# A quantised feed-forward in smaller blocks, inside an eight-core hybrid network

### What does this kernel compute?

```python
def fq_act_asym(x, qmax=255):
    xmin, xmax = jnp.minimum(x.min(), 0.0), jnp.maximum(x.max(), 0.0)
    scale = jnp.maximum((xmax - xmin) / qmax, EPS)
    zp = jnp.round(-xmin / scale)
    return (jnp.clip(jnp.round(x / scale) + zp, 0, qmax) - zp) * scale
def fq_act_sym(x, qmax=127):
    scale = jnp.maximum(jnp.abs(x).max() / qmax, EPS)
    return jnp.clip(jnp.round(x / scale), -qmax - 1, qmax) * scale
cs = 2.0 ** round_ln(max_abs_x ** 0.5 / max_abs_w1 ** 0.5)      # per channel
xq = fq_act_asym(x / cs)
h = xq @ fq_weight(w1 * cs).T + b1
h = jax.nn.gelu(h, approximate=False)
hq = fq_act_sym(h)
out = fq_act_asym(hq @ fq_weight(w2).T + b2)
t = t + out                                                      # residual
```

### What does the change do?

- The rounded rows of `w1` are signalled and turned by pairs, each pair copied to SBUF by itself. Only four of the eight small operations on the input's scale stand before its use.
- The input is rounded by blocks of 512 tokens, two by ScalarE and two by GpSimd.
- GELU and the maximum run over two banks (1,024 tokens) at once, but for the first and the last cell, in four bank pairs.
- The hidden values are rounded by blocks of 512 tokens: ScalarE three sixths, GpSimd three; ScalarE also converts two of its own to bf16.
- The output's bias, divided by the output's scale, goes into PSUM by a matmul with a row of ones. Scaling and maximum become one VectorE instruction.

```diff
-            pe.wait_ge(f_w1q, 1)
-            for kc in range(KC):
-                for j in range(NJ):
...
+            for i in range(NJ // 2):
+                pe.wait_ge(f_w1q, i + 1)
+                for kc in range(KC):
+                    for j in range(2):
+                        last = nc.tensor.transpose(ps[0:CH, 1 + i, (2 * kc + j) * P:(2 * kc + j + 1) * P],
+                                                   f_w1s[:, 2 * i + j, kc * CH:(kc + 1) * CH], ident[:, :])
+                last.then_inc(f_w1tr, 1)
...
+            for cell in range(CELLS):
+                pair, j = divmod(cell, NJ)
+                after(pe, f_gelu, gelus(cell - 3))
+                for half in range(2):
+                    nb = 2 * pair + half
+                    pe.wait_ge(f_xq_ready, nb + 1)
                     for kc in range(KC):
-                        last = nc.tensor.matmul(ps[:, j, :], f_w1t[:, kc, j * P:(j + 1) * P],
-                                                xq[:, kc, bass.ds(nb * BLK, BLK)], start=kc == 0, stop=kc == KC - 1)
+                        last = nc.tensor.matmul(ps[:, 2 * (cell % 4) + half, :], f_w1t[:, kc, j * P:(j + 1) * P],
+                                                xq[:, kc, nb * BLK:(nb + 1) * BLK], start=kc == 0, stop=kc == KC - 1)
...
+            pe.wait_ge(f_hs, 3)
             for b in range(NB):
-                pe.wait_ge(f_hq_ready, NJ * (1 + 2 * b // NB))
+                pe.wait_ge(f_hq_ready, 4 * (b // 2 + 1))
+                pe.wait_ge(f_hq_act, 2 * (b // 2 + 1))
                 for st in range(2):
+                    part = ps[:, b, st * C:(st + 1) * C]
+                    nc.tensor.matmul(part, ones[0:1, :], f_b2row[0:1, :], start=True, stop=False)
                     for j in range(NJ):
-                        last = nc.tensor.matmul(ps[:, b, st * C:(st + 1) * C], hq[:, j, b * S + st * P:b * S + (st + 1) * P],
-                                                f_w2t[:, j, :], start=j == 0, stop=j == NJ - 1)
+                        last = nc.tensor.matmul(part, hq[:, j, b * S + st * P:b * S + (st + 1) * P],
+                                                f_w2t[:, j, :], start=False, stop=j == NJ - 1)
...
-            sp.wait_ge(f_hq_ready, 2 * NJ)
+            sp.wait_ge(f_hq_ready, 4 * NBLK)
             sp.dma_start(m_raw[0], A["L3_ffn_w1"][0:P, :]).then_inc(w1_raw, 16)
...
+            pool.wait_ge(f_xs, 1)
+            for nb in range(NBLK // 2, NBLK):
...
+                    pool.tensor_scalar(u_t[:, kc, cols], u_t[:, kc, cols], fs[0:CH, 30 + kc:31 + kc], MAGIC, ALU.mult, ALU.add)\
+                        .then_inc(f_hround_pool, 1)
+            pool.wait_ge(f_hs, 2)
+            for nb in range(NBLK):
+                for j in POOL_FIRST:
+                    pool.tensor_scalar(hid[:, j, cols], hid[:, j, cols], fs[:, 43:44], MAGIC, ALU.mult, ALU.add).then_inc(f_hround_pool, 1)
-                pool.tensor_tensor(o_b, o_b, f_b2row.unsqueeze(1).to_broadcast([P, 2, C]), ALU.add).then_inc(f_obias, 1)
...
+                    nc.scalar.activation(hid[:, j, at:at + width * BLK], ps[:, bank:bank + width, :].rearrange("p b s -> p (b s)"), ACT.Gelu,
+                                         bias=f_b1[:, j:j + 1], scale=fs[:, 34 + j:35 + j]).then_inc(f_gelu, 1)
             act.wait_ge(f_hs, 2)
+            for nb in range(NBLK):
+                for j in (ACT_FIRST, *ACT_BOTH):
+                    nc.scalar.activation(hid[:, j, cols], hid[:, j, cols], ACT.Identity, ...).then_inc(f_hround, 1)
+                for n, j in enumerate(ACT_BOTH):
+                    act.wait_ge(f_hround, 3 * nb + 2 + n)
+                    nc.scalar.activation(hq[:, j, cols], hid[:, j, cols], ACT.Identity, bias=fs[:, 61:62]).then_inc(f_hq_act, 1)
...
+            step(vec.reciprocal(f_wm[0:1, :], f_s2row[0:1, :]))
+            vec.tensor_tensor(f_b2row[0:1, :], f_b2row[0:1, :], f_wm[0:1, :], ALU.mult).then_inc(f_hs, 1)
+            def output_largest(b):
+                dve.wait_ge(f_omm, b + 1)
+                vec.tensor_tensor_reduce(o_t[:, 2 * b:2 * b + 2, :], ps[:, b, 0:2 * C].rearrange("p (t c) -> p t c", c=C),
+                                         f_s2row.unsqueeze(1).to_broadcast([P, 2, C]), 1.0, 0.0, ALU.mult, ALU.max,
+                                         oext[:, 0, b:b + 1]).then_inc(f_oused, 1)
+            def output_least(b):
+                dve.wait_ge(f_oused, b + 1)
+                vec.tensor_reduce(oext[:, 1, b:b + 1], o_t[:, 2 * b:2 * b + 2, :].rearrange("p t c -> p (t c)"), AX, ALU.min)\
+                   .then_inc(f_oext, 1)
+            quantise_hidden(0)
+            quantise_hidden(1)
             for b in range(NB):
+                if b % 2 == 0 and 2 <= b // 2 + 1 < NBLK and b:
+                    quantise_hidden(b // 2 + 1)
+                output_largest(b)
+                if b:
+                    output_least(b - 1)
+            output_least(NB - 1)
```

More of the change, by code:

```diff
@@ L45, in conv_attn_hybrid_kernel @@
     QEPS = 1e-8
-    ACT_ROUNDS = 4
+    CELLS = 12
+    ACT_BOTH, ACT_FIRST = (0, 1), 2
+    POOL_FIRST = (3, 4, 5)
     ADDS = 6
@@ L250, in conv_attn_hybrid_kernel @@
         fs = view(F0 + 4480, P, [96])
-        hmax = view(F0 + 4576, P, [NJ, NBLK])
+        hmax = view(F0 + 4576, P, [CELLS + 2])
         oext = view(F0 + 4600, P, [2, NB])
@@ L306, in conv_attn_hybrid_kernel @@
         f_xs, f_xround, f_hround_pool = map(sem, ("f_xs", "f_xround", "f_hround_pool"))
-        f_obias, f_oext = map(sem, ("f_obias", "f_oext"))
+        f_hq_act, f_oext = map(sem, ("f_hq_act", "f_oext"))
         rel_ready, wqk_ready = map(sem, ("rel_ready", "wqk_ready"))
@@ L315, in conv_attn_hybrid_kernel, with gelus, cell_pieces @@
         STATS = ((22, 2, 7), (40, 1, 7), (52, 2, 0))
+        def gelus(cells):
+            return cells + (cells > 0) + (cells == CELLS)
+        def cell_pieces(cell):
+            return 2 if cell in (0, CELLS - 1) else 1
         def rows(kc):
@@ L912, in _ @@
             pool.tensor_tensor(rstd[:, 2 * NB - 2:], veps[:, 2 * NB - 2:], negh[:, 0:2], ALU.pow).then_inc(ln2f.rstd_ready, 1)
[L914 to L920, removed]
             pool.wait_ge(f_pow, 1)
@@ L925, in _ @@
             pool.tensor_tensor(fs[0:CH, 10:12], fs[0:CH, 6:8], negh[0:CH, 0:2], ALU.pow).then_inc(f_powd, 1)
[L927 to L930, removed]
-                pool.tensor_tensor(o_b, o_b, f_b2row.unsqueeze(1).to_broadcast([P, 2, C]), ALU.add).then_inc(f_obias, 1)
+            pool.wait_ge(f_xs, 1)
+            for nb in range(NBLK // 2, NBLK):
+                cols = slice(nb * BLK, (nb + 1) * BLK)
+                for kc in range(KC):
[3 more added lines that the diff above has]
+            for nb in range(NBLK):
+                cols = slice(nb * BLK, (nb + 1) * BLK)
+                for j in POOL_FIRST:
+                    pool.tensor_scalar(hid[:, j, cols], hid[:, j, cols], fs[:, 43:44], MAGIC, ALU.mult, ALU.add).then_inc(f_hround_pool, 1)
             norm_powers(ln3, 1)
@@ L1327, in _ @@
             spread_maxima(0)
-            pe.wait_ge(f_w1q, 1)
             pe.wait_ge(ln2f.ut_ready, ln2f.first + NB + 2)
-            for kc in range(KC):
-                for j in range(NJ):
[L1332 to L1335, removed]
-            pe.wait_ge(f_w1t_ready, 3)
@@ L1572, in _ @@
             act.sem_inc(ln2.ut_ready, 2)
-            act.sem_inc(f_gelu, NJ)
             act.sem_inc(m_gelu, 4)
@@ L1740, in _, with round_input @@
             act.wait_ge(f_xs, 1)
-            def round_input(half):
-                cols = slice(half * TOK // 2, (half + 1) * TOK // 2)
+            def round_input(nb):
+                cols = slice(nb * BLK, (nb + 1) * BLK)
                 for kc in range(KC):
@@ L1746, in round_input @@
                                          scale=fs[0:CH, 30 + kc:31 + kc]).then_inc(f_xround, 1)
[L1748 to L1754, removed]
-            act.wait_ge(f_hs, 1)
[L1756 to L1759, removed]
+            for nb in range(NBLK // 2):
+                round_input(nb)
@@ new lines, in _ @@
+            for i in range(NJ // 2):
+                act.wait_ge(f_w1tr, i + 1)
+                nc.scalar.activation(f_w1t[:, :, 2 * i * P:2 * (i + 1) * P], ps[0:CH, 1 + i, :].rearrange("p (k h) -> p k h", k=KC),
+                                     ACT.Identity, bias=fs[0:CH, 61:62]).then_inc(f_w1t_ready, 1)
+            act.wait_ge(f_hs, 1)
+            for cell in range(CELLS):
+                pair, j = divmod(cell, NJ)
+                pieces = cell_pieces(cell)
+                for n in range(pieces):
+                    width = 2 // pieces
+                    act.wait_ge(f_hmm, 2 * cell + n * width + width)
+                    at, bank = (2 * pair + n * width) * BLK, 2 * (cell % 4) + n * width
+                    nc.scalar.activation(hid[:, j, at:at + width * BLK], ps[:, bank:bank + width, :].rearrange("p b s -> p (b s)"), ACT.Gelu,
@@ L1760, in _ @@
```

(55 more changed lines are left out.)

### What does the profiler show before the change?

The page is one execution under the profiler, slowest core; times in us unless marked ns, Lnnn a source line. Parts: engine busy times, 40 slices in busy tenths (PEclk is TensorE's granted clock), DMA queues, the critical chain, the costliest instruction groups (busy, mean ns, idle before and its releaser), DMA issues.

```text
span 557.4 us, 7343 instructions; the slowest of 8 cores (546.8 to 557.4 us)
## 1 busy us (share of the span) xinstructions
PE 425.9 (76%) x2469; PEld 307.1 (55%) x2469; DVE 390.0 (70%) x866; ACT 228.6 (41%) x469; POOL 154.3 (28%) x191
## 2 busy tenths in 40 slices
PE   3479799989788999899978699936518371775997
PEld 3343437379565766666856577835313070453796
DVE  5899637555776677777395959979877898863432
ACT  3355422152154559866762101000428740652331
POOL 4110114230106002355318643584200253000100
PEclk9659779788688799999967589977659766867799
DMA  5400005746786554320054125690000036500000
GB/s 132 98 2 1 0 0 171 239 127 184 219 239 159 144 143 143 86 62 3 31 185 170 56 91 194 204 281 16 2 0 0 0 108 130 159 0 2 0 3 14
DMA packets 36145, 52.96 MB, mean 95 GB/s; under 512 B 6374, under 2 KB 32060, under 8 KB 35084
## 3 DMA queue, kind: packets, MB, share of 16 engines
q1 hardware_dynamic: 34108, 48.95, 29.9%
q10 hardware_dynamic: 2000, 3.54, 2.1%
HBM read 37.42 MB, written 12.44 MB: 89 GB/s over the span
## 4 chain that ended last, share of the span: by engine, by line
PE 43%; DVE 30%; SPq 8%; DMA 6%; ACT 6%; issue 4%; POOL 2%; ACTq 0%; DVEq 0%; POOLq 0%
PE ps L1181 6%; PE ps L1252 4%; PE ps L1196 4%; PE ps L1492 3%; DVE arena L2407 3%; SPq L597 3%; PE ps L1236 3%; PE ps L1482 3%; DMA arena<-in_L_ffn_b_dram 2%; PE ps L1022 2%; PE ps L992 2%; SPq L585 2%; SPq L609 2%; DVE nmx L1895 2%; DVE arena L2323 2%
## 5 line engine op out<-in xcount | busy, mean ns | idle before, releaser
L1895 DVE TENSOR_REDUCE nmx<-ps 128x2 f32<-128x512 f32 x96 | 63.2, 679 | 30.7 <-PE ps L961 30.2
L1516 ACT ACTIVATE arena<-ps 128x512 f32<-128x512 f32 x96 | 56.1, 589 | 50.6 <-PE ps L979 50.0
L961 PE MATMUL ps<-k_slot,q_slot 112*128 112x256 f32 x192 | 46.8, 335 | 3.5 <-ACT arena L1653 2.2
L979 PE MATMUL ps<-q_slot,k_slot 114*128 114x256 f32 x192 | 45.8, 326 | 3.4 <-DMA q_slot<-nmx_rows 2.5
L961 PEld LDWEIGHTS ps<-k_slot,q_slot 112*128 112x128 f32 x192 | 33.5, 214 | 12.4 <-issue 4.6
L1181 PE MATMUL ps<-arena,wqkv 96*96 96x512 f32 x64 | 37.1, 738 | 2.1 <-ACT arena L1588 2.1
L979 PEld LDWEIGHTS ps<-q_slot,k_slot 114*128 114x128 f32 x192 | 32.7, 210 | 9.1 <-ACT arena L1516 4.9
L870 POOL TENSOR_TENSOR arena<-arena 96x256 f32<-96x256 f32 x30 | 20.7, 725 | 54.0 <-ACT arena L1698 54.0
L2266 DVE TENSOR_TENSOR arena<-arena 128x1728 f32<-128x1728 f32 x16 | 32.9, 2073 | 0.1
L992 PE MATMUL ps<-arena 128*17 128x256 f32 x384 | 27.9, 412 | 0.0
L1698 ACT ACTIVATE arena<-arena,dw_sb 96x256 f32<-96x256 f32 x60 | 26.6, 497 | 0.3 <-POOL arena L877 0.3
(11 more groups left out here) (339 smaller groups left out, 1052.3 us busy)
## 6 DMA issues: line engine op xcount, KB each, us to landing
arena<-v_rows SPq DMA_DIRECT2D x16, 864.0 KB, 6.4
q_slot<-scr_q_top SPq DMA_DIRECT2D x12, 192.0 KB, 4.4
k_slot<-scr_k_top SPq DMA_DIRECT2D x12, 192.0 KB, 3.5
arena<-in_L_ffn_w_dram SPq DMA_DIRECT2D x1, 2304.0 KB, 13.2
q_slot<-arena SPq DMA_DIRECT2D x18, 96.0 KB, 3.0
res<-in_x_dram SPq DMA_DIRECT2D x4, 384.0 KB, 6.4
v_rows<-arena SPq DMA_DIRECT2D x8, 192.0 KB, 2.0
arena<-in_L_ffn_w_dram SPq DMA_DIRECT2D x1, 1536.0 KB, 9.9
```

The source lines that it names most:

```text
L961: last = nc.tensor.matmul(ps[:, SCORE_BANKS[j % 3], st * S:(st + 1) * S], q[0:-2, st * P:(st + 1) * P], k[0:-2, :], start=True, stop=True)
L979: last = nc.tensor.matmul(ps[:, 2 + i % 2, tt * S:(tt + 1) * S], k[:, tt * P:(tt + 1) * P], q[:, :], start=True, stop=True)
L1516: nc.scalar.activation(probs[:, i % 8, :], ps[:, 2 + i % 2, :], ACT.Exp).then_inc(a.p_ready, 1)
L1895: vec.tensor_reduce(mine, ps[:, SCORE_BANKS[j % 3], :].rearrange("p (t s) -> p t s", s=S), AX, ALU.max, negate=True).then_inc(a.mx_ready, 1)
```

### How fast was the old version?

| | before |
|---|---|
| time, median of 3 runs | 558.94 us (557.08 to 568.65) |
| the profiled execution's own time | 559.12 us |
| its span on the slowest core (core 3) | 557.4 us |
| spans of all cores | 546.8 to 557.4 us |
| busy: PE / DVE / ACT / POOL | 425.9 / 390.0 / 228.6 / 154.3 us |
| chain that ended last: PE / DVE / SPq / DMA / ACT | 43 / 30 / 8 / 6 / 6% |

### What was expected?

The prediction took the feed-forward as a serial chain, with TensorE becoming the limit in the output. Start 3.1 + GELU 1 + output 3.7 - later weights 1 = 6.8 us saved, giving 552 us, between 546.5 and 558.

### Faster or slower?

New time over old: 1.0186, so slower.

The changed kernel takes 569.62 us (median; 565.73 to 570.46) against 558.01 for the kernel before: a ratio of 1.0186, 95% interval 1.0148 to 1.0224. It is slower by 10.4 us by the ratio (11.6 between the medians), where some 7 us less had been forecast. The interval leaves open whether it is slower by more than 2%.

The account below looks back on a forecast made before the run.

Parts of the forecast that it names:

- The output: From hidden scale to last minimum, TensorE becoming the limit: 19.9 us instead of 23.6, so 3.7 us saved.
- two images at the low clock (5.4), six at 1.65 (9.9): TensorE's output matmuls with bias: two images take 5.4 us at the low clock, then six at 1.65 take 9.9.
- The low-clock image: One image's output on TensorE before the clock rises, bias matmuls included: two such images put at 5.4 us.
- the sentence on how the time might end slower: Low clock all through the output: eight images at about 3.2 us, some 30 us, whole about 561; slower by over 2% 0.04.
- Start of the output: First rounded block of 512 hidden tokens ready for the output's matmuls 3.1 us behind the hidden scale.
- Start of the layer: Weight copies and input rounding before the first hidden maximum: that maximum at 420.4 instead of 423.53, 3.1 us saved.
- GELU: ScalarE's GELU calls, ten over two banks and four over one: some 0.1 us fixed cost saved each, 1 us.
- The later weights: Third layer's weights, asked for when the last rounding is done: their splitting may wait about 1 us, given back.

### Why was the prediction wrong?

The main cause of the measured outcome: the bias matmuls use one row of the array and take up 46% of TensorE's time in the output (0.93 of 2.01 us a half image, which is the bias's pair of passes and six bf16 matmuls), and for as long as they ran between the others the clock stayed at 1.2 GHz. The output, from the hidden scale to the last minimum, took 37.7 us instead of 23 to 24. With the bias left out the changed kernel took 549.60 us; with the same fp32 passes on 128 rows, 554.02; as it is, 569.62. Of the 20 us between the first and the last, about 4.4 are the passes' own time (554.02 - 549.60). The other 15.6 are one row's doing: about 10 the clock, since 16 half images of 1.65 us at 1.2 GHz would have been 26.4 us where the 128-row form took 16.4, and about 5.8 the breaks, since at 1.2 GHz a half image takes 2.01 us with one-row passes and 1.65 with 128-row ones. It is the rows and not the precision: with five bf16 passes of one row in place of the two fp32 ones the kernel took 568.30 us and the clock stayed at 1.2 GHz on all eight cores, and with the same five on 128 rows it took 556.91 and the clock rose. One row kept the clock down without the breaks as well: with all the one-row passes put ahead, following one another without a break for 10.5 us, the clock stayed at 1.2 GHz too.

Point by point:

- **The step that failed** is "two images at the low clock (5.4), six at 1.65 (9.9)". In the trace before, the clock rose during the third image of the output, and the prediction has it rise there again, in a stream of which nearly half is now one-row matmuls. In its place came eight images at 0.50, 4.02 us each, 32.2 us. The size at the full clock was right: with 128-row passes an image took 1.70 us there. But even that form needed 22.0 to 22.8 us from the scale to the last minimum, not 19.9: an image at 1.2 GHz took 3.3 us and not 2.7, and the output began later (on one core 447.14 against a scale at 442.4, 4.7 us behind it and not 3.1). The whole kernel was then 4 us faster than before (554.02), not 6.8.
- **The low-clock image** was put at 2.7 us (5.4 for two), and at 3.2 in the sentence on how the time might end slower. It took 4.02: a pair of one-row fp32 passes takes 0.93 us there, where a pair of 128-row passes takes 0.69 (0.35 at the full clock), and the six matmuls after it 1.07 and not 0.96, because weights are not loaded ahead when the rows change (a load begins with its matmul, where with 128 rows it begins 0.16 to 0.32 us ahead). That sentence named the state that came, a clock that is low all through the output, without a reason for it. It gave 561 us, and the range ended at 558; slower by over 2% had a chance of 0.04. What hung on one unproved rise of the clock deserved a larger chance and its full price.
- **Start of the output.** It was put 3.1 us behind the scale; it began 3.9 us behind it. VectorE spent 1.34 us on the reciprocal of one row of 192 before its first rounding, and a block of 512 tokens took ScalarE 3.35 us, not 3.1. That is 0.8 us of the 18 that the output missed its forecast by.
- **Start of the layer.** 3.1 us were forecast, 1.9 came (input's maximum to the first hidden maximum, medians of eight cores: 12.95 before, 11.04 after).
- **GELU.** 1 us was forecast, about 0.5 came (first hidden maximum to hidden scale, medians of eight cores: 18.4 to 17.9). No row of the trace before shows the 0.1 us a call; in the trace after, a call of 1,024 tokens holds ScalarE for 1.13 us where two of 512 took 1.35, so 0.2 us a call was saved, twice the forecast. Most of it was lost again in front: ScalarE now waits 2.6 us for TensorE's first cells (1.4 + 1.2; before, 0.8). Seven of the eight cores began these cells at 0.50, where before it was four; on the one core that began them at 1.00, the stretch took 16.4.
- **The later weights.** The wait of about 1 us did not show in the changed kernel, whose output ends too late for it. It did show with the bias left out: 2.1 to 5.8 us before the first splitting, so this term was too small.

Added up, 1.9 and 0.5 us were won, and the output lost 14.2 where 3.7 had been forecast as a gain: 11.8 us slower, as the medians have it (11.6).

The rest of the change was worth at most 8.4 us, or 1.5% (0.9849, interval 0.9809 to 0.9889): that is what came with the bias matmuls left out, and an upper bound, since the bias was then added nowhere. Not tried: the rest of the change with the bias added on GpSimd as before.

### What carries over to other kernels?

Adding a vector through a row of ones looks cheap on TensorE, but a stream with much of its time in one-row matmuls ran here at half the clock, and so did the full matmuls between them; the same passes spread over 128 rows, with the operand divided by 128, gave it back, and let the weights load ahead. Before a trace's clock is carried over to a changed stream, ask what the matmuls of that stream fill, and give the case in which the clock stays low its full price and a fair chance. A profile that shows TensorE 100% busy says nothing on the clock: read the granted clock of that stretch beside it.

### What did the runs show of the hardware?

- TensorE, busy for 32 us on end, stayed at 0.50 with 46% of its time in one-row fp32 passes (0.93 of 2.01 us), and so it did with five one-row bf16 passes (0.91 of 1.98 us). With 128 rows in the same passes it reached 0.95 to 1.00. With one one-row bf16 pass (0.27 of 1.34 us) six cores rose and two did not. Where it turns was not measured, and no number of rows between 1 and 128 was tried.
- Matmuls of one row between matmuls of 128 break the stream: at 0.50 a half image (two fp32 passes and six bf16 matmuls of 192 columns) took 2.01 us, against 1.65 with the same passes on 128 rows. The load itself is no longer or shorter: the first pair of loads took 0.50 us with one row and 0.50 with 128. The Trainium skill, "TensorE: Matmul & The Clock Gate", section "Step-by-step: what each phase is for", says of the weight load that "row count K doesn't matter here"; these two numbers agree.
- VectorE's reciprocal is slow: 1,341 ns for 192 elements on one partition and 1,353 on 128, against 164 for a single element, so about 6.2 ns an element ((1,341 - 164) / 191). A product of the same row took 0.60 us.
